# Running totals of softmax probabilities: begun in place, with GpSimd additions and accumulating transfers

### What does this kernel compute?

```python
# x (4, 1024, 512), ctx (4, 1601, 256); 16 heads of 32; everything float32
def linear_attn(x):        # the stage before
    q = softmax(x @ Wq, axis=-1); k = softmax(x @ Wk, axis=-2); v = x @ Wv
    return (q @ (k.T @ v) / sqrt(32) / 512) @ Wo + bo

def xattn(x, ctx):         # the stage that is changed
    att  = where(causal, q @ k.T / sqrt(32), -inf)        # q, k, v: x @ W + b, by heads
    y    = softmax(att, axis=-1) @ v                      # 1024 queries x 1024 keys
    attc = qc @ kc.T / sqrt(32)                           # kc, vc from ctx: 1601 keys
    y    = y + softmax(attc, axis=-1) @ vc
    return y @ Wp + bp

x = layernorm(x + linear_attn(x))
x = layernorm(x + xattn(x, ctx))
x = layernorm(x + top1_experts(x))     # 8 experts of 512 x 512, one chosen per token
```

### What does the change do?

The first one or two exponentials of each sum are written by ScalarE straight into a running total. One total of a sum (`pool_sum`) is fed by in-place additions on GpSimd, the other (`dma_sum`) by transfers from SBUF to SBUF that add to their destination. In `PLAN` a letter stands for each key tile: `p` and `d` begin the two totals, `P` and `D` are added to them, and `N` goes to TensorE by itself. The ring of other exponentials has six blocks. Totals are in two pairs, used by alternating sums. The terms of a sum and their slots follow from `PLAN`. The semaphores of the stage before are cleared at the start of this one, so their range is handed over.

```diff
--- before.py
+++ after.py
@@ -618,9 +618,10 @@
             row(0)
             with dve.Fori(1, B) as b:
                 row(b)
-
-
-def softmax_attention_stage(nc, dram, const):
+        return range(weights_loaded.num, v_stored[-1].num + 1)
+
+
+def softmax_attention_stage(nc, dram, const, used_semaphores):
 
 
 
@@ -645,9 +646,9 @@
         qs = [[sb(f"qs{a}{p}", [HL + 1, QC, HG, BANK], F16) for p in range(2)] for a in range(2)]
         ks = [[sb(f"ks{a}{p}", [HL + 1, HG, (S, N)[a]], F16) for p in range(2)] for a in range(2)]
         vs = [[sb(f"vs{a}{p}", [P, (ST, NT)[a], P], F32) for p in range(2)] for a in range(2)]
-        PROBS, ADD_SLOTS = 8, 2
+        PROBS = 6
         prob = sb("prob", [P, PROBS, HG, BANK], F32)
-        prob_sum = sb("prob_sum", [P, ADD_SLOTS, HG, BANK], F32)
+        pool_sum, dma_sum = ([sb(f"{n}{a}", [P, HG, BANK], F32) for a in range(2)] for n in ("pool_sum", "dma_sum"))
         CROSS_PARTS = -(-S // BANK)
         UN = HG * QT
         part = [sb("part_cross", [P, UN, CROSS_PARTS], F32), sb("part_self", [P, UN, QC], F32)]
@@ -665,7 +666,8 @@
         negmax_ready = sem("negmax_ready")
         shift_loaded = [[sem(f"shift_loaded{c}{a}") for a in range(2)] for c in range(QC)]
         score_psum, prob_ready, pv_done = sem("score_psum"), sem("prob_ready"), sem("pv_done")
-        prob_added, den_done = sem("prob_added"), sem("den_done")
+        pool_added, dma_added, dma_begun = sem("pool_added"), sem("dma_added"), sem("dma_begun")
+        den_done = sem("den_done")
         y_copied, den_copied = sem("y_copied"), sem("den_copied")
         rec_ready, y_scaled, y_sum = sem("rec_ready"), sem("y_scaled"), sem("y_sum")
         y_stored = [sem(f"y_stored{c}") for c in range(QC)]
@@ -674,7 +676,6 @@
             return SLAST if a == CROSS and kt == ST - 1 else P
 
         TURN_DELAY = 7
-        TERM_STEPS = 4
         ADD_DELAY = 6
 
 
@@ -736,30 +737,42 @@
 
 
 
-        def whole(s):
-            c, a, kt, *_ = steps[s]
-            return keys(a, kt) == P and not (a == SELF and kt * P >= c * BANK)
+        PLAN = {(0, CROSS): "pdPPDPPNDPPPD", (0, SELF): "pPPP",
+                (1, CROSS): "pdPPDPPNDPPPD", (1, SELF): "pdPPDNNN"}
+        role = [PLAN[c, a][kt] for c, a, kt, *_ in steps]
+        total_of = {"p": pool_sum, "P": pool_sum, "d": dma_sum, "D": dma_sum}
+        pool_adds = [s for s in range(STEPS) if role[s] == "P"]
+        dma_adds = [s for s in range(STEPS) if role[s] == "D"]
+        in_ring = [s for s in range(STEPS) if role[s] not in "pd"]
+
+        def opening(s):
+
+            return max(i for i in range(s + 1) if role[i] == role[s].lower())
 
         terms = []
         for n in range(SUMS):
-            s = min(i for i in range(STEPS) if sum_of[i] == n)
-            while s <= last_step[n]:
-                of = [s]
-                while whole(s) and len(of) < TERM_STEPS and of[-1] < last_step[n] and whole(of[-1] + 1):
-                    of.append(of[-1] + 1)
-                slot = of[-1] + (ADD_DELAY if len(of) > 1 else 1)
+            of_sum = [s for s in range(STEPS) if sum_of[s] == n]
+            found = [(s + 1, (s,)) for s in of_sum if role[s] == "N"]
+            for letters in ("pP", "dD"):
+                of = tuple(s for s in of_sum if role[s] in letters)
+                if of:
+                    found.append((of[-1] + (ADD_DELAY if len(of) > 1 else 1), of))
+            latest = next((i for i in range(STEPS) if sum_of[i] == n + 2), STEPS + 1) - 1
+            for slot, of in sorted((min(slot, latest), of) for slot, of in found):
                 if terms:
                     before, slot_before = terms[-1]
                     slot = max(slot, slot_before + (sum_of[before[0]] != n))
-                terms.append((tuple(of), slot))
-                s += len(of)
+                terms.append((of, slot))
         TERMS = len(terms)
-        added = [i for i in range(TERMS) if len(terms[i][0]) > 1]
-        adds = [(i, s) for i in added for s in terms[i][0][1:]]
-        ADDS = len(adds)
-        add_of = {s: adds.index((i, max(s, terms[i][0][1]))) for i in added for s in terms[i][0]}
         SLOTS = max(STEPS + 1, terms[-1][1] + 1)
         term_of = {s: i for i, (of, _) in enumerate(terms) for s in of}
+
+        def home(s):
+
+            if role[s] in "pd":
+                return total_of[role[s]][sum_of[s] % 2]
+            return prob[:, in_ring.index(s) % PROBS]
+
         first_term = [min(i for i in range(TERMS) if sum_of[terms[i][0][0]] == n) for n in range(SUMS)]
         last_term = [max(i for i in range(TERMS) if sum_of[terms[i][0][0]] == n) for n in range(SUMS)]
         den_slot = [terms[i][1] for i in last_term]
@@ -848,6 +861,7 @@
         @block.sync
         def _(sp):
             def first():
+                sp.sem_clear(used_semaphores)
                 for a in (CROSS, SELF):
                     stage(sp, 0, 0, a)
                 stage(sp, 1, 1, CROSS)
@@ -880,21 +894,26 @@
                 for p in range(2):
                     pool.memset(ks[a][p][HL:HL + 1, :, :], SHIFT).then_inc(shift_set, 1)
 
-            def add(g, j):
-
-                i, s = adds[j]
-                q, first_step = added.index(i), terms[i][0][0]
+            def add(g, s):
+
+                c, a, kt, f, *_ = steps[s]
+                k, first = keys(a, kt), opening(s)
+                total = total_of[role[s]][sum_of[s] % 2]
                 pool.wait_ge(prob_ready, g * PROB_COUNT + (s + 1) * HG)
-                total = prob_sum[:, q % ADD_SLOTS]
-                if s == first_step + 1:
-                    so_far = prob[:, first_step % PROBS]
-                    if not (isinstance(g, int) and g == 0 and q < ADD_SLOTS):
-                        m = user_before(q, len(added), ADD_SLOTS)
-                        pool.wait_ge(den_done, g * TERMS + (added[m] + 1 - (TERMS if m < 0 else 0)))
+                pool.wait_ge(pv_done, g * STEPS + (first + 1))
+                if role[s] == "P":
+                    j = pool_adds.index(s)
+                    if not (isinstance(g, int) and g == 0 and j == 0):
+                        pool.wait_ge(pool_added, g * len(pool_adds) + j)
+                    pool.tensor_tensor(total[0:k, :, f:BANK], total[0:k, :, f:BANK], home(s)[0:k, :, f:BANK], ALU.add)\
+                        .then_inc(pool_added, 1)
                 else:
-                    so_far = total
-                    pool.wait_ge(prob_added, g * ADDS + j)
-                pool.tensor_tensor(total, so_far, prob[:, s % PROBS], ALU.add).then_inc(prob_added, 1)
+                    j = dma_adds.index(s)
+                    if not (isinstance(g, int) and g == 0 and j == 0):
+                        pool.wait_ge(dma_added, g * (16 * len(dma_adds)) + 16 * j)
+                    pool.sem_inc(dma_begun, 1)
+                    pool.dma_start(total[0:k, :, f:BANK], home(s)[0:k, :, f:BANK], accum_op=ALU.add)\
+                        .then_inc(dma_added, 16)
 
             def scale(g, n):
 
@@ -915,9 +934,8 @@
                         pool.wait_ge(shift_set, 5)
                         pool.dma_start(dram.x_sorted.rearrange("j p d -> p j d"),
                                        zeros[:, :].unsqueeze(1).broadcast_to([P, SORTED_TILES, D])).then_inc(zeroed, 16)
-                    for j in range(ADDS):
-                        if adds[j][1] == s:
-                            add(g, j)
+                    if s < STEPS and role[s] in "PD":
+                        add(g, s)
                     for n in range(SUMS):
                         if min(den_slot[n] + 4, SLOTS) == s:
                             scale(g, n)
@@ -984,7 +1002,7 @@
                     pe.wait_ge(values_staged[a][p], g // 2 * VALUES_LOADED[a] + VALUES_LOADED[a])
                 for h in range(HG):
                     r = slice(h * DH, (h + 1) * DH)
-                    last = pe.matmul(ps_y[r, f:BANK], vs[a][p][0:k, kt, r], prob[0:k, s % PROBS, h, f:BANK],
+                    last = pe.matmul(ps_y[r, f:BANK], vs[a][p][0:k, kt, r], home(s)[0:k, h, f:BANK],
                                      start=first, stop=last_of_sum, tile_position=(0, h * DH), skip_group_check=True)
                 last.then_inc(pv_done, 1)
 
@@ -994,12 +1012,13 @@
                 _, a, kt, f, *_ = steps[of[0]]
                 k = keys(a, kt)
                 n = sum_of[of[0]]
-                if i in added:
-                    pe.wait_ge(prob_added, g * ADDS + (adds.index((i, of[-1])) + 1))
-                    term = prob_sum[:, added.index(i) % ADD_SLOTS]
+                if role[of[-1]] == "P":
+                    pe.wait_ge(pool_added, g * len(pool_adds) + (pool_adds.index(of[-1]) + 1))
+                elif role[of[-1]] == "D":
+                    pe.wait_ge(dma_added, g * (16 * len(dma_adds)) + 16 * (dma_adds.index(of[-1]) + 1))
                 else:
                     pe.wait_ge(prob_ready, g * PROB_COUNT + (of[0] + 1) * HG)
-                    term = prob[:, of[0] % PROBS]
```

(28 more changed lines are left out.)

### What does the profiler show before the change?

How to read it: one execution, slowest core, us unless ns; L and a number is a source line. 1 busy time by engine, 2 the same in 40 slices (tenths; PEclk the granted TensorE clock), 3 DMA queues, 4 the chain that set the end, 5 groups by cost and what they waited for, 6 DMA issues and landing times. The chain is left out here.

```text
span 3570.0 us, 63347 instructions
## 1 busy us (share of the span) xinstructions
PE 3231.6 (91%) x19253; PEld 1257.2 (35%) x19254; DVE 2332.2 (65%) x4319; ACT 1682.2 (47%) x3230; POOL 1861.7 (52%) x698
## 2 busy tenths in 40 slices
PE   6998999999989999999999999999999999777391
PEld 3444444444423333333333333333333333233150
DVE  4433433443458888788788887887888888367246
ACT  4222223222306666566566665665665666545012
POOL 2010010100027878788688787878878878733304
PEclk9999999999979999999999999999999999889695
DMA  5032140230362411221121121122112111053356
GB/s 180 30 138 67 51 158 27 92 125 18 122 175 74 131 40 31 57 63 36 29 63 36 30 61 40 28 60 64 27 37 63 36 28 39 7 194 127 137 173 208
DMA packets 162801, 276.89 MB, mean 78 GB/s; under 512 B 15551, under 2 KB 84081, under 8 KB 160818
## 3 DMA queue, kind: packets, MB, share of 16 engines
q1 hardware_dynamic: 149906, 226.82, 21.2%
q0 software_dynamic: 12576, 45.95, 3.7%
HBM read 158.14 MB, written 114.31 MB: 76 GB/s over the span
## 5 line engine op out<-in xcount | busy, mean ns | idle before, releaser
L1053 ACT ACTIVATE prob<-ps_score 128x512 f32<-128x512 f32 (+4 forms) x2432 | 1195.4, 567 | 651.6 <-PE ps_score L968 526.5
L1084 DVE TENSOR_REDUCE part_cross<-ps_max 128x1 f32<-128x400 f32 (+1 forms) x2048 | 1029.7, 566 | 209.2 <-PE ps_max L951 207.4
L897 POOL TENSOR_TENSOR prob_sum<-prob_sum,prob 128x2048 f32<-128x2048 f32 x224 | 1015.7, 4534 | 20.9 <-ACT prob L1053 4.4
L951 PE MATMUL ps_max<-ks,qs 96*128 96x400 f16 (+5 forms) x2816 | 940.8, 341 | 23.6 <-DMA qs<-qc_scratch 15.3
L968 PE MATMUL ps_score<-qs,ks 97*128 97x512 f16 (+4 forms) x2432 | 854.2, 369 | 32.5 <-issue 17.6
L897 POOL TENSOR_TENSOR prob_sum<-prob 128x2048 f32<-128x2048 f32 x112 | 508.0, 4536 | 222.1 <-ACT prob L1053 222.1
L987 PE MATMUL ps_y<-prob,vs 128*32 128x512 f32 (+4 forms) x4864 | 611.6, 575 | 9.7 <-ACT y_raw L1067 6.3
L951 PEld LDWEIGHTS ps_max<-ks,qs 96*128 96x128 f16 x2816 | 266.5, 97 | 817.2 <-DVE part_cross L1084 495.0
L1084 DVE TENSOR_REDUCE part_self<-ps_max 128x1 f32<-128x512 f32 (+3 forms) x768 | 395.5, 550 | 162.4 <-PE ps_max L954 130.0
L968 PEld LDWEIGHTS ps_score<-qs,ks 97*128 97x128 f16 (+1 forms) x2432 | 235.4, 99 | 314.4 <-ACT prob L1053 148.0
L1108 DVE RECIPROCAL rec<-den 128x128 f32<-128x128 f32 x256 | 214.3, 905 | 47.6 <-ACT den L1072 47.1
(11 more groups left out here) (242 smaller groups left out, 4002.9 us busy)
## 6 DMA issues: line engine op xcount, KB each, us to landing
ks<-kc_scratch SPq DMA_DIRECT2D x51, 400.2 KB, 6.2
qs<-qc_scratch SPq DMA_DIRECT2D x102, 128.0 KB, 7.3
vs<-vc_scratch SPq DMA_DIRECT2D x17, 768.0 KB
kc_scratch<-strips SPq DMA_DIRECT2D x32, 400.2 KB, 3.3
vc_scratch<-v_out SPq DMA_DIRECT2D x48, 256.0 KB, 2.3
qs<-q_scratch SPq DMA_DIRECT2D x96, 128.0 KB, 4.9
ks<-k_scratch SPq DMA_DIRECT2D x48, 256.0 KB, 4.7
x<-in_x POOLq DMA_DIRECT2D x5, 2048.0 KB, 8.9
```

Source lines behind the costliest of these rows:

```text
L897: pool.tensor_tensor(total, so_far, prob[:, s % PROBS], ALU.add).then_inc(prob_added, 1)
L951: last = pe.matmul(bank[:, 0:n_k], qs[a][p][0:HL, c, h, t * P:(t + 1) * P], ks[a][p][0:HL, h, k0:k0 + n_k], start=True, stop=True)
L1053: act.activation(prob[0:k, s % PROBS, h, f:BANK], ps_score[0:k, n % RING, f:BANK], ACT.Exp, scale=SCALE / WEIGHT ** 2).then_inc(prob_ready, 1)
L1084: dve.tensor_reduce(part[a][:, u, i:i + 1], bank[:, 0:n_k], AX.X, ALU.max).then_inc(max_done, 1)
```

### How long did it take before?

| | |
|---|---|
| median of 3 runs | 3568.83 us (3568.22 to 3571.55) |
| span of the profiled execution | 3570.0 us |
| TensorE matmul busy | 3231.6 us, 91% of the span |
| VectorE busy | 2332.2 us, 65% |
| GpSimd busy | 1861.7 us, 52% |
| ScalarE busy | 1682.2 us, 47% |
| hardware-queue DMA | 226.82 MB, 21.2% of 16 engines |
| software-queue DMA | 45.95 MB, 3.7% of 16 engines |

### What did the forecast say?

TensorE was taken to bound the attention stage. Denominator work of 4.02 us a group, 64 us over 16 groups, less 11 us for VectorE's maxima and late transfers, gave 3569 - 53 = 3516 us, range 3496 to 3572.

### Faster or slower?

Change in run time: +0.48%.

The kernel after takes 3585.05 us (median of 4 runs, 3584.21 to 3589.06) against 3568.52 us for the kernel before in the same session. The ratio is 1.0048, with a 95% interval of 1.0036 to 1.0060, so it is slower by about 16.5 us. The profiled execution spans 3582.6 us, 12.6 us more than the one before.

A forecast was written before the change was run, and what follows sets the result against it.

The forecast's parts named there:

- What bounds the stage, and what the removed blocks are worth: Attention stage: TensorE bounds it, so removing denominator blocks saves nearly their busy time, 4.02 us a group, 64 us in all.
- VectorE's maxima and some late transfers: Attention stage: 11 us taken off the 64 us, as TensorE's weight loads already await the maxima and a few transfers are late.
- How long a transfer takes: Accumulating transfers into the totals, up to 1 MB each: 7 to 11 us allowed, from 4.5 us estimated for a plain 1 MB.
- That it fits: Attention group: transfers lie 13 us apart and a ring slot is wanted six slots later, so 7 to 11 us fits.
- Which transfers: Attention group: of seven accumulating transfers, only the last cross transfer was named as narrow, ending just ahead of its denominator block.
- GpSimd gets lighter: GpSimd in an attention group: 19 additions for 21, about 80 us for 95, plus seven DMA issues.
- The way to the other side: Attention stage: transfers over 16 us delay GpSimd's additions; ScalarE, then TensorE stand some 6 us a group, 3601 us; slower 0.17.

### Why was the prediction wrong?

The forecast was 3516 us, 53 us faster; measured were 3585 us, 16.5 us slower than before. The main cause is that TensorE stands at denominator blocks whose accumulating transfer has not landed. With the transfers cut to 8 KB or less, and everything else as in the changed kernel, the time was 3516.7 us: the late landings cost 68 us, and they turn a gain of 54 us into a loss of 16.5. About three quarters of the cost is TensorE's idle time; the rest goes with more time at half clock. (A slot is below the stretch of one key tile, 3.2 us in the mean; a group has about 40.)

- **What bounds the stage, and what the removed blocks are worth: right.** The forecast took 4.02 us of TensorE's denominator work a group, 64 us in all, less 11 us for VectorE's maxima and some late transfers. The kernel before with most of that work cut gained 42.7 us for 51 us of work, 84%, and the changed kernel with small transfers gained 54.5 us, 85% of 64. That 53 and 54.5 us lie so close is in part luck: within the attention stage 46 of the 64 us came back, so 18 were missing there and not 11, and the other 8 us of the gain came behind it, from causes that the forecast did not name.
- **How long a transfer takes: right, but for one in seven.** 7 to 11 us were allowed for up to 1 MB; the medians are 7.0 us for 1 MB and 8.1 us for the half-size one. One transfer a group, issued beside the loads of the next keys, takes 12.3 us in the mean.
- **That it fits, "narrowly where the last cross transfer ends just ahead of its denominator block": wrong.** This is the step that failed. The forecast set the transfer's time against the slots and put the time in GpSimd's queue ahead of it at nothing, without a reason. In the changed kernel three additions of 4.57 us stand before that issue, 13.7 us of work in about 9 us of slots, so it goes out 4.5 us after its data is ready. 4.5 + 8.1 = 12.6 us against the 11.0 us after which TensorE comes to the block; without the queue the transfer alone, 8.1 us, would have fitted. With GpSimd's additions made tiny and the transfers whole, the issue went out after 0.7 us, and the kernel took 3523.8 us, 61 us less.
- **Which transfers: too few were looked at.** Three blocks wait, and not one. The last transfer of the second cross sum is issued 7.0 us late and meets the loads, but has six slots, and costs 0.2 us a group. That of the second self sum may be issued only when it has landed, has four slots, and holds the end of every other group for about 2 us; with small transfers the last two slots together are shorter by 1.7 us in the mean.
- **GpSimd gets lighter: right, and no help.** It fell from 317 to 285 us of 400. A share of 71% does not show the queue at the moment of an issue.
- **The way to the other side** was seen as transfers of over 16 us, with ScalarE held because the ring of its exponentials is full, 3601 us. Nearly all landings took half that, and the stall came at the denominator instead. ScalarE's ring was held only in the first group, for 5.3 us, by a transfer that took 17.7 us behind the 32.5 us one that writes zeros. The range up to 3572 us gave this side too little room for a margin that the forecast itself called narrow.

A plan with the same number of blocks, in which no late tile goes by a transfer (the last cross tile goes straight to TensorE, and GpSimd adds the others) and all results are kept, took 3546.9 us, 38 us less than the changed kernel. It agrees with the cause on a whole kernel, though not in its full size. Whether the blocks could be placed two slots later, like the one that hardly waits, was not tried.

That the traffic of the transfers itself slows the stage was not found: with 94 GB/s moved in place of 46, the slots without a late block took the same time within 0.03 us, but for one in which the clock was at half more often. Why over a quarter of the removed work is not returned within the stage was not isolated. In groups 2 to 14 the work removed is 52 us, but TensorE's busy time falls by 40 us with small transfers, so most of what is missing is more busy time in its other products. TensorE's weight loads wait for VectorE 457 us, where they waited 441 before, which would fit VectorE as a cause, but no run changed VectorE's part alone.

### What carries over to other kernels?

Time a transfer from when its data is ready, not from its issue: add what its issuing engine still has in its queue at that moment, and compare the sum with when the consumer arrives, for each consumer by itself. An engine at 71% busy can still be 4.5 to 7 us behind where it matters, as long as one to one and a half of its additions take. When work is moved to an asynchronous helper, give it the early tiles of a sum and leave the last ones to whoever is nearest to the consumer.

### What did the runs show of the hardware?

- An accumulating transfer between places in SBUF, 128 partitions of 8 KB, lands 7.0 us after its issue (median), 6.9 at the least; one of 65 partitions takes no less, 8.1 us. Beside loads, or behind a transfer of 32.5 us, they took up to 13.1 and 17.7 us. One that adds 64 bytes on each partition lands in 2.0 us.
- The smallest of them is not safe from its neighbours. Issued while the next keys and values were being loaded, the transfer of 64 bytes a partition took 9.4 us (mean of 14 groups; 10.2 at most).
- Moving twice the bytes, 94 for 46 GB/s, left the time of nearly all slots of matmuls, exponentials and maxima unchanged to 0.03 us; the one that grew, by 0.18 us, takes 2.87 us in both at whole clock.
- With TensorE's waits its granted clock fell a little more often: 0.98 as mean of 1300 to 2900 us against 0.99 before and 0.99 with small transfers. It is at one of two levels, whole or half (2.4 and 1.2 GHz). In the kernel after, TensorE waited 1.76 us up to 2103.37 us for a late landing, and then worked at 0.50 from 2104.6 to 2107.2 us, where a matmul of 512 columns took up to 0.61 us in place of 0.39. In the kernel before it falls as well, in slots 0 and 1 of every other group from the fourth on, after TensorE has waited 2.5 to 4.1 us where the program's loop turns.
